# Expert tiles with packed share and place, results scattered to token order, and one second router for all rows

**Profiler page.** How to read it: one execution, slowest core, us unless ns; L and a number is a source line. 1 busy time by engine, 2 the same in 40 slices (tenths; PEclk the granted TensorE clock), 3 DMA queues, 4 the chain that set the end, 5 groups by cost and what they waited for, 6 DMA issues and landing times.

```text
span 1565.5 us, 17079 instructions
## 1 busy us (share of the span) xinstructions
PE 1130.1 (72%) x5604; PEld 764.3 (49%) x5604; DVE 945.0 (60%) x2633; ACT 514.8 (33%) x1424; POOL 313.7 (20%) x368
## 2 busy tenths in 40 slices
PE   3479984999749997499975555568879595967551
PEld 2247652466515674255644344445555555454441
DVE  6795867968688676896653111137584847573212
ACT  1236532456224462253622222213324141421110
POOL 0120022210312003130022025542130302010253
PEclk9789996899969998699998898988979696988885
DMA  9999100000000000000037776631010100014553
GB/s 295 362 324 322 34 20 8 8 1 1 28 0 8 1 1 28 1 1 1 1 116 248 205 222 178 197 121 31 8 41 7 34 11 14 4 35 143 171 172 105
DMA packets 64568, 137.20 MB, mean 88 GB/s; under 512 B 11360, under 2 KB 47232, under 8 KB 63328
## 3 DMA queue, kind: packets, MB, share of 16 engines
q1 hardware_dynamic: 53984, 99.39, 20.0%
q0 software_dynamic: 10496, 36.71, 7.7%
HBM read 116.41 MB, written 53.22 MB: 108 GB/s over the span
## 4 chain that ended last, share of the span: by engine, by line
PE 51%; DVE 20%; DMA 11%; issue 7%; POOL 5%; ACT 4%; SPq 1%; POOLq 0%; DVEq 0%; ACTq 0%
PE bank L743 34%; DMA pairs<-packed,arena 5%; PE bank L933 5%; DMA pairs<-packed 5%; PE bank L1105 4%; ACT pairs L1173 2%; POOL packed L625 2%; PE bank L918 2%; PE bank L1098 1%; POOL pairs L634 1%; POOL pairs L657 1%; PE bank L1006 1%; DVE pairs L1462 1%; PE bank L883 1%; PE bank L768 1%
## 5 line engine op out<-in xcount | busy, mean ns | idle before, releaser
L743 PE MATMUL bank<-pairs 128*128 128x128 f32 (+2 forms) x1692 | 341.0, 351 | 24.2 <-DVE pairs L608 16.4
L743 PEld LDWEIGHTS bank<-pairs 128*128 128x128 f32 x1692 | 238.4, 209 | 67.5 <-issue 54.0
L1173 ACT ACTIVATE pairs<-bank 128x512 f32<-128x512 f32 (+3 forms) x303 | 155.0, 535 | 322.1 <-PE bank L1006 69.1
L743 PE MATMUL bank<-arena,pairs 128*128 128x512 f32 (+3 forms) x640 | 229.8, 507 | 21.7 <-ACT pairs L1173 15.7
L657 POOL TENSOR_TENSOR pairs<-pairs,neg_half 128x1 f32<-128x1 f32 x104 | 64.0, 616 | 767.8 <-DVE pairs L1463 767.6
L1834 DVE TENSOR_TENSOR pairs<-pairs,bank 128x128 f32<-128x128 f32 x94 | 27.1, 289 | 254.0 <-ACT pairs L1342 230.2
L743 PEld LDWEIGHTS bank<-arena,pairs 128*128 128x128 f32 (+1 forms) x640 | 112.1, 183 | 107.1 <-issue 68.0
L1006 PE MATMUL bank<-ident,pairs 128*128 128x128 f32 x188 | 44.3, 322 | 152.2 <-DMA pairs<-packed,arena 78.1
L933 PE MATMUL bank<-arena,pairs 128*128 128x256 f32 x512 | 119.5, 381 | 5.4 <-ACT pairs L1173 5.1
L1006 PEld LDWEIGHTS bank<-ident,pairs 128*128 128x128 f32 x188 | 22.0, 155 | 188.2 <-DMA pairs<-packed,arena 96.3
L933 PEld LDWEIGHTS bank<-arena,pairs 128*128 128x128 f32 x512 | 94.5, 189 | 31.5 <-ACT pairs L1173 11.9
(11 more groups left out here) (211 smaller groups left out, 1779.0 us busy)
## 6 DMA issues: line engine op xcount, KB each, us to landing
pairs<-L_experts SPq DMA_DIRECT2D x50, 384.0 KB, 3.3
results<-pairs SPq DMA_DIRECT2D x94, 128.0 KB, 1.8
pairs<-packed SPq DMA_DIRECT2D x48, 128.0 KB, 3.3
arena<-L_ffn_W SPq DMA_DIRECT2D x2, 1024.0 KB, 6.3
arena<-ctx SPq DMA_DIRECT2D x16, 128.0 KB, 2.3
arena<-L_xattn_Wq SPq DMA_DIRECT2D x1, 2048.0 KB, 14.2
arena<-L_xattn_Wo SPq DMA_DIRECT2D x1, 2048.0 KB, 18.5
arena<-L_ffn_wq SPq DMA_DIRECT2D x1, 2048.0 KB, 12.5
```

Source lines behind the costliest of these rows:

```text
L743: ins = pe.matmul(o, l, r, start=(k == 0), stop=(k == len(pairs) - 1))
L1173: return act.activation(o, src, ACT.Copy, scale=scale)
```

**Starting point.**

| what | before |
|---|---|
| time, median of 3 runs (lowest to highest) | 1564.58 us (1560.6 to 1564.59) |
| profiled execution: its own time / its span | 1567.23 us / 1565.5 us |
| mean granted TensorE clock | 0.881 |
| PE busy | 1130.1 us (72%) |
| DVE busy | 945.0 us (60%) |
| ACT busy | 514.8 us (33%) |
| POOL busy | 313.7 us (20%) |
| chain that ended last: PE / DVE / DMA / issue | 51% / 20% / 11% / 7% |
| PE idle before the row transposes (line 1006), mostly ended by DMA from packed | 152.2 us |
| loads of expert weights and of rows by SyncE, results stored | 384.0, 128.0 and 128.0 KB each |
| DMA moved | 137.20 MB |

**Reference program.**

```python
def experts(x, n_choice):              # L1: 32 experts, 4 choices; L3: 16 experts, 2 choices
    prob = softmax(xn @ Wr)            # xn: normalised x, one row a token, 1024 rows
    val, idx = top_k(prob, n_choice)
    share = val / sum(val)
    y = 0
    for k in range(n_choice):
        g, u, d = Wg[idx[:, k]], Wu[idx[:, k]], Wd[idx[:, k]]   # 256x128, 256x128, 128x256
        y += share[:, k] * ((silu(xn @ g) * (xn @ u)) @ d)
    return x + y + (silu(xn @ sWg) * (xn @ sWu)) @ sWd
```

**Modification.** Rows of `packed` grow from 256 to 258 elements: the row's share and the row of `results` where its outcome belongs travel with it. There are now two `packed` buffers, one for each expert layer, each filled before use, and the fill has 56 blocks where it had 32. Each tile's outcome is multiplied by the share as it leaves PSUM and scattered by GpSimd's indirect DMA to token order, so that a plain DMA fetches all of a token's results and VectorE only adds. The further tiles are loaded by SyncE at addresses read from registers; the ring has eight slots. The second router leaves its turns: a turn only makes its logits, and after the last turn one pass over all 1024 rows does the rest, with 16 scatters behind it. The order in which the two threads are merged on each engine (MERGE) is another, the preparation of the L2 weights on GpSimd is moved in between the tiles, and the reload of the context goes from SyncE to GpSimd.

```diff
+ROW = D + 2
+PACKED_ROWS = (32 * 8 + 32) * P
...
-    packed, results = scratch[0], dict(L1=scratch[1], L3=scratch[2])
+    packed, results = dict(L1=scratch[0], L3=scratch[1]), dict(L1=scratch[2], L3=scratch[3])
+    real = {L: v[PACKED_ROWS:] for L, v in results.items()}
...
-        NW = 4
+        t_tiles = [take(32) for _ in range(4)]
+        t_rows, t_experts = take(32, dt=I32), take(32, dt=I32)
+        x_space = take(8 * ROW)
+
+
+        NW = 8
         TILES = dict(L1=63, L3=31)
         ring_w = [W[k % 2].big_ends[:, 768 * (k // 2):768 * (k // 2) + 768] for k in range(NW)]
-        ring_x = [W[k % 2].kv[:, D * (k // 2):D * (k // 2) + D] for k in range(NW)]
+        ring_x = [x_space[:, ROW * k:ROW * k + ROW] for k in range(NW)]
...
-                def fetch(t, what):
-                    if t >= E:
-                        return
-                    if t >= NW:
-                        sp.wait_ge(s("tile_down"), F + t - NW + 1)
-                    if "w" in what:
-                        sp.dma_start(ring_w[t % NW], A[f"{L}_experts"][t * P:t * P + P]).then_inc(s(f"tile_in{t % NW}"), 16)
-                    if "x" in what:
-                        sp.dma_start(ring_x[t % NW], packed[t * NTOK:t * NTOK + P]).then_inc(s(f"tile_in{t % NW}"), 16)
-
+                def first_row(t, fixed, found, most):
+                    if t < E:
+                        return fixed
+                    if t == E:
+                        sp.wait_ge(s("tables"), 1 + (L == "L3"))
+                    return sp.value_load(found[0:1, t - E:t - E + 1], min_val=0, max_val=most)
+
+                def fetch_w(t):
+                    row = first_row(t, t * P, t_experts, (E - 1) * P)
+                    sp.dma_start(ring_w[t % NW], A[f"{L}_experts"][bass.ds(row, P)]).then_inc(s(f"tile_in{t % NW}"), 16)
+
+                def fetch_x(t):
+                    row = first_row(t, t * NTOK, t_rows, PACKED_ROWS - P)
+                    sp.dma_start(ring_x[t % NW], packed[L][bass.ds(row, P)]).then_inc(s(f"tile_in{t % NW}"), 16)
+
+                N = TILES[L]
                 for t in range(NW):
-                    fetch(t, "w")
+                    fetch_w(t)
                 for p in RP:
                     sp.wait_ge(st("scattered", p), scattered(L))
                 for t in range(NW):
-                    fetch(t, "x")
-                for t in range(TILES[L]):
-                    sp.wait_ge(s("tile_y"), F + t + 1)
-                    sp.dma_start(results[L][t * P:t * P + P], ring_y[t % 4]).then_inc(s(f"tile_out{t % 4}"), 16)
-                    fetch(t + NW, "wx")
+                    fetch_x(t)
+                for t in range(N):
+                    if t + NW < N:
+                        sp.wait_ge(s("tile_down"), F + t + 1)
+                        fetch_w(t + NW)
+                    if 0 <= t - 2 < N - NW:
+                        sp.wait_ge(s(f"tile_out{(t - 2) % 4}"), out_slot(L, (t - 2) % 4, t - 2))
+                        fetch_x(t - 2 + NW)
                     yield t
...
-            for k in range(32):
-                load("packed", packed[k * NTOK:(k + 1) * NTOK].rearrange("(p a) d -> p (a d)", p=P), A["c_zero"])
+            for L in ("L1", "L3"):
+                for k in (*range(EXPERTS[L]), *range(32, PACKED_ROWS // NTOK)):
+                    part = slice(k * NTOK, (k + 1) * NTOK)
+                    load("packed", *(v[part].rearrange("(p a) d -> p (a d)", p=P) for v in (packed[L], A["c_unused"])))
...
+            all_out(sp, "L3")
+            for b in range(B):
+                src = real["L3"][b * 2 * P:(b + 1) * 2 * P].rearrange("(p k) d -> p (k d)", p=P)
+                sp.dma_start(gathered3[:, b], src).then_inc(s(f"tile_in{b}"), 16)
...
-            def scatter(L, i, p, rows):
-                pool.wait_ge(st("route_dve", p), nth(i, 3, 3 * turns_before(L) + 2))
-                if L == "L1" and i == 0:
+            def scatter(i, p):
+                pool.wait_ge(st("route_dve", p), nth(i, 3, 2))
+                pool.wait_ge(st("route_exp", p), nth(i, 2))
+                if i == 0:
                     landed(pool, "packed")
-                for k in range(CHOICES[L]):
+                for k in range(4):
                     if k:
                         yield
-                    pool.indirect_dma_start(packed, bass.IndirectOffsetOnAxis(W[p].r_slot[:, k:k + 1], 0), rows, None)\
+                    pool.indirect_dma_start(packed["L1"], bass.IndirectOffsetOnAxis(W[p].r_slot[:, k:k + 1], 0),
+                                            W[p].r_rows[:, k, :], None)\
                         .then_inc(st("scattered", p), 16)
 
             def experts(L):
 
                 E, F = EXPERTS[L], FIRST_TILE[L]
-                pool.wait_ge(s("tables"), 1 + 2 * (L == "L3"))
-                for t in range(E, TILES[L]):
-                    pool.wait_ge(s("tile_down"), F + t - NW + 1)
-                    pool.indirect_dma_start(ring_w[t % NW], None, A[f"{L}_experts"],
-                                            bass.IndirectOffsetOnAxis(t_experts[:, t - E:t - E + 1], 0))\
-                        .then_inc(s(f"tile_taken{t % NW}"), 16)
-                    pool.indirect_dma_start(ring_x[t % NW], None, packed,
-                                            bass.IndirectOffsetOnAxis(t_rows[:, t - E:t - E + 1], 0))\
-                        .then_inc(s(f"tile_taken{t % NW}"), 16)
+                for t in range(TILES[L]):
+                    pool.wait_ge(s("tile_y"), F + t + 1)
+                    place = ring_x[t % NW][:, D + 1:D + 2].bitcast(U32)
+                    pool.indirect_dma_start(results[L], bass.IndirectOffsetOnAxis(place, 0), ring_y[t % 4], None)\
+                        .then_inc(s(f"tile_out{t % 4}"), 16)
                     yield t
-                pool.wait_ge(s("tables"), 2 + 2 * (L == "L3"))
-                for k in range(4):
-                    t = max(t for t in range(TILES[L]) if t % 4 == k)
-                    pool.wait_ge(s(f"tile_out{k}"), out_slot(L, k, t))
-
-            def gather(L, b, k, dst, sem):
-                pool.indirect_dma_start(dst, None, results[L],
-                                        bass.IndirectOffsetOnAxis(t_places[:, b, k:k + 1], 0)).then_inc(sem, 16)
...
+            padding = pad()
             for t in experts("L1"):
+                if t >= 12 and t % 4 == 0:
+                    next(padding, None)
+            for t in padding:
                 pass
+
+            def gather(i, p):
+                src = real["L1"][(PAIR * i + p) * 4 * P:(PAIR * i + p + 1) * 4 * P]
+                pool.dma_start(gathered[p], src.rearrange("(p k) d -> p (k d)", p=P)).then_inc(st("gathered", p), 16)
+
+            def again_ct(i, p):
+                n = PAIR * i + p
+                pool.dma_start(W[p].ct, rows(A["ctx_2048"])[:, :, n * P:(n + 1) * P]).then_inc(st("gathered", p), 16)
+
             for p in RP:
-                for k in range(4):
-                    gather("L1", p, k, gathered[p][:, k, :], st("gathered", p))
+                again_ct(0, p)
+            all_out(pool, "L1")
+            for p in RP:
+                gather(0, p)
...
+            pool.wait_ge(st("route_dve", 0), 4 * TURNS + 2)
+            for n in range(B):
+                pool.wait_ge(st("route_exp", n % 2), 2 * TURNS + n // 2 + 1)
+                for k in range(2):
+                    pool.indirect_dma_start(packed["L3"], bass.IndirectOffsetOnAxis(slot3[:, 2 * n + k:2 * n + k + 1], 0),
+                                            rows3[:, n, k, :], None).then_inc(st("scattered", n % 2), 16)
             for t in experts("L3"):
                 pass
-            for b in range(B):
-                for k in range(2):
-                    gather("L3", b, k, gathered3[:, b, k, :], s(f"tile_taken{b // 2}"))
...
+                    if g == 0 and L == "L3":
+                        pe.wait_ge(st("route_dve", 0), 4 * TURNS + 1)
+                        pe.wait_ge(st("route_dve", 1), 4 * TURNS)
+                        flat = lambda v: v.rearrange("p b e -> p (b e)")
+                        pe.matmul(bank[1][:, 0:B * 16], tri, flat(sums3), start=True, stop=False)
+                        for n in range(B - 1):
+                            ins = pe.matmul(bank[1][:, (n + 1) * 16:B * 16], ones[:],
+                                            sums3[:, n].unsqueeze(1).to_broadcast([P, B - 1 - n, 16]), start=False, stop=n == B - 2)
+                        ins.then_inc(st("route_pe", 0), 1)
...
+                copy(w.r_rows[:, :, 0:D], w.h0.unsqueeze(1).to_broadcast([P, 4, D])).then_inc(st("route_exp", p), 1)
...
+                copy(rows3[:, PAIR * i + p, :, 0:D], W[p].h0.unsqueeze(1).to_broadcast([P, 2, D])).then_inc(st("route_exp", p), 1)
...
-                    dve.tensor_scalar(ring_y[t % 4], bank[3 + 4 * (t % 2)][:, 0:D], 1.0, None, ALU.mult).then_inc(s("tile_y"), 1)
```

(182 more changed lines are left out.)

158 lines of the change are left out of this document (63 added, 95 removed).

**After the run.** New time over old: 0.9405, so faster.

| what | before | after |
|---|---|---|
| time, median | 1564.59 us | 1471.44 us (1466.02 to 1475.77, 4 runs) |
| ratio to before | | 0.9405, 95% interval 0.9367 to 0.9443 |
| profiled execution: span | 1565.5 us | 1470.7 us |
| mean granted TensorE clock | 0.881 | 0.883 |

What follows compares the result with a forecast made beforehand. Both expert stages were taken as bound by the arrival of their operands. Terms -75 - 13 - 8 - 2 + 27 + 13 = -58 us, from 1564.6 to 1507 us, 8 times in 10 between 1478 and 1542.

Steps and rivals of the forecast that it cites:

- Tiles bound by the arrival of operands, freed by eight slots: Both expert stages, L1 and L3: tiles wait for rows from packed, as four slots leave only two tiles of look-ahead.
- The size of that gain: Expert tiles of L1 and L3: 2.7 us a tile with eight slots, 0.8 us saved on each of 94, 75 us.
- The router taken out of the weave, with the simpler hand-over: Attention weave and hand-over after L1: removing the second router's chains and rank products saves 8 us, the simpler hand-over 2.
- The end: Kernel's end: sixteen gathers taking 20 us give way to the last scatter and eight plain loads taking 7; 13 us saved.
- The longer fill: Kernel's start: packed's fill grows from 32 to 56 blocks, ending near 240 us; the first scatter must wait, 27 us lost.
- The router behind the last turn: After the last turn, before L3: sixteen scatters behind one router, formerly spread, cost 13 us more.
- The way to a slower kernel: Expert tiles: SyncE's register reads and issues hold them at 3.5 us, losing the 75 us saving; 1582 us, slower 0.06.

**Why the prediction was right in direction and too small.**

The main cause of the measured 93 us is the look-ahead of the expert tiles. With the number of slots alone raised from four to eight in the kernel before, and nothing else of the change, the kernel took 1443.8 us against 1564.8: 121 us less. The two tile stages account for it, 229.9 to 153.8 us and 112.0 to 63.3 us. All the rest of the change together, gains in the attention weave and at the end against losses at the start, behind the second router and in the tiles, made the kernel slower, to 1471.4 us.

Point by point, forecast against measured:

- **Tiles bound by the arrival of operands, freed by eight slots.** Right, and shown both ways: eight slots alone gave the gain, and only four weight slots in the changed kernel put 53 us back, with PE waiting 106 us for weights.
- **The size of that gain.** This is the step that failed: 2.7 us a tile was taken, 0.8 us saved on each of 94 tiles, 75 us in all. Measured were 2.54 us in L1 and 2.27 us in L3, and the two stages gave 111.7 us. About 13 of the missing 36.7 us lie in the pace before, taken as 3.5 us a tile from a stage of 217 us that no row showed; cut at the same events as after, the stages took 229.9 and 112.0 us, 3.65 and 3.61 us a tile. The rest lies in the pace after. The forecast had itself found PE's burst of 1.9 us and a transfer of 2.3 us a tile, and then added 0.4 us for which no row stood. The transfer bound was too high as well: 292 GB/s at full share of the DMA engines was read from a stage that waits, while the changed kernel's stages ran at 273 GB/s for a share of 0.90 and 238 GB/s for 0.76, 303 and 313 at full share, and those with eight slots alone at 288 for 0.92 and 254 for 0.79, 313 and 322. And the ring is filled before the stage begins: with eight slots alone, L3's 63.3 us at 254 GB/s move 16.1 MB, which is 24 tiles of 0.66 MB and not 31. PE was busy 52.9 of these 63.3 us and waited for rows before only some of the tiles, 1.3 us at the longest.
- **The router taken out of the weave, with the simpler hand-over: 10 us.** Measured 25.2 us. With the router's per-turn work (18 small dependent VectorE operations, an exponential and the rank products) put back as dead work the stage took 365.1 us, against 336.6 with the change and 361.8 before, so the router's work is worth the whole gain, within the 3 us by which the dead work overshoots it. The forecast priced the eight routers at 8 us with no row behind it, as if they were mostly hidden. PE was busy only 79% and VectorE 66% of that stage before, and yet the work did not fit into the gaps: PE stood 20.4 us before four of the rank products for VectorE's part of the router. The dead work had no such wait and cost as much, so the exact way is not settled. The hand-over itself gave nothing: PE and VectorE were preparing the next layer's weights until then in both kernels (VectorE's first sum of gathered rows came 17.3 us after the last tile before, 17.8 after).
- **The end: 13 us.** Measured 15.4 us.
- **The longer fill: 27 us lost.** Right in kind: with 24 more blocks the first scatter, which waits for the end of the fill, went from 212.6 to 244.5 us. Issuing the 20 blocks of the second buffer later gave back 32 us. The forecast named the scatter as the one that waits; the load of the next context waited too, and PE stood 31.7 us for it. Both waits ended at 244 us, and which of them cost the time was not separated. The start lost 40.3 us in all. With the later fill 5.5 us were left of them; whether the added copies of rows or the new merging took those was not tried.
- **The router behind the last turn: 13 us.** Measured 17.1 us; sixteen scatters, 1.27 us apart, carry it.
- **The way to a slower kernel, SyncE's register reads holding the tiles at 3.5 us.** It did not come at that price, but the mechanism is there. SyncE's loads at addresses from registers went out 1.10 us apart, a register read of 0.27 us and further register work before each issue of 0.33 us. Two a tile make 2.20 us, and the further tiles of L1 came 2.21 us apart. So by the trace these reads and issues hold the further tiles, at 2.2 us and not at 3.5; no run took them away, and the DMA engines were busy to a share of 0.86 there as well. They bought nothing over GpSimd's gathers, which with eight slots alone gave 2.23 us there. The fixed tiles came slower than with eight slots alone, 2.80 against 2.58 us in L1 and 2.18 against 1.72 in L3, and the two stages together took 13 us more. The chain of the changed kernel has 2.5% of its span, 37 us, in the landing of scattered results, for which each load of rows must wait because the rows hold the addresses of their results; that this is the 13 us was not tested by itself.

In sum the forecast was 58 us and the profiled spans differ by 94.9: 36.7 us too little for the tiles, 15.2 for the weave, 2.4 for the end, against 13.3 and 4.1 too little for the costs at the start and before the L3 tiles. The time fell 7 us below the range of 1478 to 1542 us.

**What to carry to other kernels.**

Where a stage waits for its operands while its bound by every engine is far lower, price the deeper ring by that bound (here 2.0 to 2.5 us a tile against a burst of 1.9) and not by a cautious step from the old pace, and take off what the ring loads before the stage begins. Among the bounds count that of the engine that issues the loads: once eight slots were there, SyncE's two loads a tile, 1.10 us apart, matched the 2.2 us a tile at which the further ones came. Try the number of slots alone before rebuilding how loads and results travel: one constant gave 121 us here, with the rebuilt paths the tile stages took 13 us longer and the end 15 us less, and the change as a whole gave 28 us less than the constant alone. A long fill that nothing reads soon belongs behind the loads that are read soon; the same 20 blocks cost 32 us at the start and nothing in the total when issued behind the last context load.

**What the runs showed of the hardware.**

- SyncE issued 32 blocks of 1 MB, DRAM to DRAM, in 20.7 us, 0.65 us each, but 56 of them in 105 us: the issues took 0.51 us at the shortest and 5.5 us at the longest, and SyncE issued nothing else meanwhile. The first 30 went out in 22.5 us and the other 26 in 82.6 us, 3.2 us each, which is near the pace at which the blocks moved (56 from 58 to 244 us, 3.3 us each). So the issue itself was held once enough lay ahead of it.
- An indirect DMA of GpSimd took 1.25 to 1.27 us from issue to issue in both kernels (0.95 us and a gap of 0.30 us); a plain load by SyncE 0.33 to 0.45 us. A load by SyncE whose address is read into a register first took 1.10 us from issue to issue.
- In the changed kernel a load of 384 KB of weights landed after 4.8 us (median), and after 3.5 us with four slots for the weights, while the kernel with the longer landing was the faster one by 53 us: each load was asked for eight tiles ahead. In the kernel before it was 3.3 us for SyncE's loads and 3.9 us for GpSimd's gathers. The Trainium skill, page "DMA: Bandwidth & Descriptors", section "Anatomy of one DMA — SWDGE (gpsimd) path", has a fit of 2.0 us and the bytes over 436 GB/s for one DMA of GpSimd, an estimated 2.9 us for 384 KB; the 3.9 us of the gathers lies 1 us above it, beside other loads and stores, and the 3.3 us on SyncE's queue is nearer.
